# Two mixtures of experts rebuilt on pairs of sequences in 64-row TensorE tiles, in a four-layer float32 network

**Profile.** The page is one execution under the profiler, slowest core; times in us unless marked ns, Lnnn a source line. Parts: engine busy times, 40 slices in busy tenths (PEclk is TensorE's granted clock), DMA queues, the critical chain, the costliest instruction groups (busy, mean ns, idle before and its releaser), DMA issues. The chain is left out here.

```text
span 4766.2 us, 79933 instructions
## 1 busy us (share of the span) xinstructions
PE 3740.7 (78%) x28174; PEld 2273.7 (48%) x28329; DVE 2824.2 (59%) x4913; ACT 1897.8 (40%) x5181; POOL 495.7 (10%) x327
## 2 busy tenths in 40 slices
PE   4940069969999785999999599869998388648998
PEld 4940035548888552555555356543332255343332
DVE  8934566666665564777777666743334666544443
ACT  0100046635555222555555366624443244313333
POOL 4876300000000000011011000000000000000000
PEclk9999999979999576999999799969998699759999
DMA  0001100000000000000000000000000000000000
GB/s 32 13 22 24 26 1 0 0 5 2 0 0 2 2 0 2 1 1 0 0 0 1 5 0 0 10 0 0 0 0 0 3 0 0 9 0 0 0 0 18
DMA packets 32386, 21.51 MB, mean 5 GB/s; under 512 B 26037, under 2 KB 27318, under 8 KB 31864
## 3 DMA queue, kind: packets, MB, share of 16 engines
q0 software_dynamic: 8224, 10.50, 1.1%
q1 hardware_dynamic: 23018, 9.30, 0.8%
q10 hardware_dynamic: 1008, 0.05, 0.0%
HBM read 16.69 MB, written 3.15 MB: 4 GB/s over the span
## 5 line engine op out<-in xcount | busy, mean ns | idle before, releaser
L1951 ACT ACTIVATE l1f_probs<-psum,l1f_top 128x128 f32<-128x128 f32 x1024 | 291.8, 368 | 331.7 <-DVE l1f_top L1759 331.4
L2691 DVE TENSOR_TENSOR mixl2f_scaled<-mixl2f_act_t,psum 128x1024 f32<-128x1024 f32 x128 | 156.3, 1221 | 254.4 <-ACT mixl2f_act_t L2715 252.6
L2691 DVE TENSOR_TENSOR mixl3f_scaled<-mixl3f_act_t,psum 128x1024 f32<-128x1024 f32 x128 | 156.3, 1221 | 253.0 <-ACT mixl3f_act_t L2715 251.2
L2715 ACT ACTIVATE mixl2f_act_t<-psum 128x512 f32<-128x512 f32 x288 | 171.9, 597 | 293.5 <-PE psum L2746 290.1
L2746 PE MATMUL psum<-l2f_xt,l2f_w 128*128 (+1 forms) x576 | 287.1, 621 | 0.0
L2029 PE MATMUL psum<-l1f_keys,l1f_q 128*128 128x512 f32 x512 | 267.9, 605 | 8.2 <-issue 4.9
L2715 ACT ACTIVATE mixl3f_act_t<-psum 128x512 f32<-128x512 f32 x256 | 152.9, 597 | 279.7 <-PE psum L2746 279.7
L2746 PE MATMUL psum<-l3f_xt,l3f_w 128*128 (+1 forms) x512 | 255.2, 621 | 0.0
L1262 PE MATMUL psum<-cellcount_chot,cellcount_rhot 128*128 128x32 bf16 x2048 | 207.5, 284 | 40.1 <-DVE cellcount_chot L1250 38.5
L379 PE MATMUL psum<-ident,last_edge 128*128 128x128 f32 x1 | 0.4, 448 | 296.8 <-PEq L53 296.8
L1759 DVE TENSOR_REDUCE l1f_top<-psum 128x4 f32<-128x512 f32 x256 | 176.6, 690 | 89.9 <-PE psum L2029 81.0
(11 more groups left out here) (750 smaller groups left out, 8520.1 us busy)
## 6 DMA issues: line engine op xcount, KB each, us to landing
tok_rows<-in_L_tok_emb,tok_index POOLq DMA_INDIRECT x128, 2.4
out<-h SPq DMA_DIRECT2D x1, 2048.0 KB
cellkeys_rows<-in_L_attn_edge_index SPq DMA_DIRECT2D x1, 1024.0 KB
cellkeys_cols<-in_L_attn_edge_index SPq DMA_DIRECT2D x1, 1024.0 KB
edge_keys<-cellkeys_key SPq DMA_DIRECT2D x1, 1024.0 KB
h<-in_L_tok_emb,tok_index POOLq DMA_INDIRECT x64, 2.4
cellfind_keys<-edge_keys,cellfind_chunk POOLq DMA_INDIRECT x32, 3.2
cellfind_vals<-in_L_attn_edge_values,cellfind_chunk POOLq DMA_INDIRECT x32, 3.2
```

Source lines behind the costliest of these rows:

```text
L1951: ins = nc.scalar.activation(probs[:, u % 4, h], ps[:, SC + u % 2, h * N:(h + 1) * N], ACT.Exp, bias=top[:, u % 4, h:h + 1])
L2691: vec.tensor_tensor(scaled[:, e % 2], act_t[:, e % 3], bc(ps[:, SPREAD + e % 2, :].rearrange("p (o n) -> p o n", o=1), [P, HC, TOK]), ALU. ...
L2715: nc.scalar.activation(act_t[:, e % 3, c, :], ps[:, HIDDEN + n % HB, :], ACT.Gelu).then_inc(S["active"], 1)
```

**Timings so far.**

- measured, median (lowest to highest): 4770.31 us (4769.52 to 4771.8)
- span of the profiled execution: 4766.2 us
- PE busy: 3740.7 us (78%)
- DVE busy: 2824.2 us (59%)
- ACT busy: 1897.8 us (40%)
- in 3188 to 3640 us (within L2's mixture): PE, DVE, ACT busy, granted clock: 449.35, 169.14, 181.56 of 452 us, 1.00
- in 4304 to 4755 us (L3's mixture): PE, DVE, ACT busy, granted clock: 433.05, 179.97, 172.11 of 451 us, 1.00
- in 4160 to 4304 us (L3's blocks in front of it): PE, DVE, ACT busy, granted clock: 63.74, 71.80, 23.55 of 144 us, 0.50
- one group of L3's mixture (starts 4690.47 and 4718.29 us in the chain of waits): 27.82 us
- Gelu of one hidden chunk on ACT, 128x512: 597 ns, x288 in L2, x256 in L3
- multiply by the share on DVE, 128x1024: 1221 ns, x128 in L2, x128 in L3

**Computes.**

```python
def _L2_ffn_ref(x, Wr, W1s, b1s, W2s, b2s, W1p, b1p, W2p, b2p):   # F = 256, E = 8, K = 2
    shared = gelu(x @ W1s + b1s) @ W2s + b2s
    rw = jax.nn.softmax(x @ Wr, axis=-1)
    topw, topi = jax.lax.top_k(rw, K)
    topw = topw / jnp.sum(topw, axis=-1, keepdims=True)
    mask = jnp.sum(jax.nn.one_hot(topi, E, dtype=topw.dtype) * topw[..., None], axis=-2)
    h = gelu(jnp.einsum('bsd,edf->bsef', x, W1p) + b1p)
    priv = jnp.einsum('bsef,efd->bsed', h, W2p) + b2p
    return shared + jnp.einsum('bsed,bse->bsd', priv, mask)

def _L3_ffn_ref(x, Wr, br, ln_g, ln_b, W1, b1, W2, b2):           # the same, no shared expert
    probs = jax.nn.softmax(xt @ Wr + br, axis=-1)
    top_p, top_idx = jax.lax.top_k(probs, 2)
    weights = top_p / top_p.sum(axis=-1, keepdims=True)
    xn = (xt - mu) * jax.lax.rsqrt(var + LN_EPS)
    xe = xn[None, :, :] * ln_g[:, None, :] + ln_b[:, None, :]
    h = jax.nn.gelu(jnp.einsum('end,edh->enh', xe, W1) + b1[:, None, :], approximate=False)
    y = jnp.einsum('enh,ehd->end', h, W2) + b2[:, None, :]
    ...
h = h + _L2_ffn_ref(_layernorm(h, axis=-1), ...)
h = h + _L3_attn_ref(_layernorm(h, axis=-1), ...)
h = h + _L3_ffn_ref(_layernorm(h, axis=-1), ...)
```

**Modification.**

`mix_pairs` takes the place of `mix_experts`. Tokens stay channel-major, but two sequences share a column: one on partitions 0 to 63, the other on 64 to 127, with no row of ones. `w1` is loaded into both halves. A hidden chunk is two matmuls with 64 rows and 128 columns at row tiles 0 and 64, for 512 tokens each, into two banks; the spread and the share of `b2` do the same. The tile is 8 sequences (1024 tokens), so the loop of 16 groups becomes 8, written out. `b1` is added by ScalarE's activation (`bias=`), which takes 128x1024 at a time; VectorE multiplies in place, one chunk of both halves at a time, and the output is four matmuls instead of two. The spread has one pair of banks instead of two single ones. Both halves of PSUM's output are copied (one by VectorE, one by ScalarE) and turned back.

In front, `pair_front_parts` normalises, turns and routes eight sequences at once, in the block that centres and loads, with a router matrix of 16 columns; `share_parts` is `route` with the split of the shares in three bfloat16 parts and their turn behind it, once for all tokens. In L3 the second layer norm is no longer computed from the data: the tokens are already centred, and its variance is taken from the first one's sum of squares (`k.sqsum`), folded into `rstd`, while the logits are multiplied by the inner root. `inner_center` and the second turn are gone. The weights are loaded by 15 DMAs with the router's own ones ahead.

```diff
+def pair_front_parts(k, s, xt, router, ps, LG, TU):
+    nc = k.nc
+    xs = s.sb("xs", [P, 2, GROUP, P])
+    names = "pair_normed pair_made pair_kept routed".split()
+    S = {n: s.sem(n) for n in names}
+    def on_vector(dve):
+        for i in range(PGROUPS):
+            if i >= 2:
+                dve.wait_ge(S["pair_made"], i - 1)
+            g = slice(8 * i, 8 * i + 8)
+            nc.vector.tensor_tensor(xs[:, i % 2].rearrange("p m (z d) -> p (m z) d", z=2), k.xc[:, g, :],
+                                    bc(k.rstd[:, g, :], [P, 8, D]), ALU.mult).then_inc(S["pair_normed"], 1)
+    def on_scalar(act):
+        for i in range(PGROUPS):
+            act.wait_ge(S["pair_made"], i + 1)
+            nc.scalar.copy(xt[:, GROUP * i:GROUP * i + GROUP, :], ps[:, TU + i % 2, :].rearrange("p (m n) -> p m n", m=GROUP)).then_inc(S["pair_kept"], 1)
+    def on_tensor(pe):
+        def routes(i):
+            pe.wait_ge(S["pair_kept"], i + 1)
+            for m in range(GROUP * i, GROUP * i + GROUP):
+                ins = nc.tensor.matmul(ps[:, LG, m * 16:m * 16 + 16], xt[:, m, :], router[:], start=True, stop=True)
+            ins.then_inc(S["routed"], 1)
+        for i in range(PGROUPS):
+            pe.wait_ge(S["pair_normed"], i + 1)
+            if i >= 2:
+                pe.wait_ge(S["pair_kept"], i - 1)
+            for b in range(GROUP):
+                ins = nc.tensor.transpose(ps[:, TU + i % 2, b * N:(b + 1) * N], xs[:, i % 2, b, :], k.ident[:])
+            ins.then_inc(S["pair_made"], 1)
+            if i >= 1:
+                routes(i - 1)
+        routes(PGROUPS - 1)
+    return on_vector, on_scalar, on_tensor, S["routed"]
+def share_parts(k, tag, logits, parts_t):
+    nc = k.nc
+    E, PARTS = 8, 3
+    with Scope(nc, f"share{tag}") as s:
+        shape = [P, SEQS, E]
...
+        parts = s.sb("parts", [P, PAIRS2, 2, D], BF16)
+        identb = s.sb("identb", [P, P], BF16)
+        flat = s.ps("turned", [P, 2, 8, P], BF16)
+        step, shifted, exped, made, ready, turned, kept = (s.sem(n) for n in "step shifted exped made ready turned kept".split())
+        block = s.block()
+        @block.gpsimd
+        def _(pool):
+            nc.gpsimd.iota(weight[:, 0, :], [[-1, E]], E, 0, allow_small_or_imprecise_dtypes=True).then_inc(made, 1)
+            nc.gpsimd.memset(parts[:], 0.0).then_inc(made, 1)
+        @block.scalar
+        def _(act):
+            act.wait_ge(shifted, 1)
+            nc.scalar.activation(prob[:], prob[:], ACT.Exp).then_inc(exped, 1)
+            for i in range(PAIRS2 // 8):
+                act.wait_ge(turned, i + 1)
+                nc.scalar.copy(parts_t[:, 8 * i:8 * i + 8, :], flat[:, i % 2]).then_inc(kept, 1)
+        @block.tensor
+        def _(pe):
+            pe.wait_ge(ready, 1)
+            for i in range(PAIRS2 // 8):
+                if i >= 2:
+                    pe.wait_ge(kept, i - 1)
+                for b in range(8):
+                    ins = nc.tensor.transpose(flat[:, i % 2, b], parts[:, 8 * i + b].rearrange("p z c -> p (z c)"), identb[:])
+                ins.then_inc(turned, 1)
+        @block.vector
+        def _(dve):
+            vec = nc.vector
+            link = Link(dve, step)
+            link(vec.tensor_copy(identb[:], k.ident[:]))
...
+            part = [parts[:].rearrange("p m z c -> p (m z) c")[:, :, n * E:(n + 1) * E] for n in range(PARTS)]
+            link(vec.tensor_copy(part[0], prob[:]))
+            link(vec.tensor_tensor(prob[:], prob[:], part[0], ALU.subtract))
+            link(vec.tensor_copy(part[1], prob[:]))
+            link(vec.tensor_tensor(prob[:], prob[:], part[1], ALU.subtract))
+            link(vec.tensor_copy(part[2], prob[:]))
+            vec.sem_inc(ready, 1)
+def mix_pairs(k, tag, xt, parts_t, w1, w2, b1, b2x, shared):
+    nc = k.nc
+    HC, E, PARTS = 2, 8, 3
+    ALL = E + (1 if shared else 0)
+    NH = ALL * HC
+    with Scope(nc, f"mix{tag}") as s:
+        pick_f = s.sb("pick_f", [P, E, P])
+        pick = s.sb("pick", [P, E, P], BF16)
+        b2rest = s.sb("b2rest", [P, D])
+        b2_parts = s.sb("b2_parts", [P, 2, 2, D], BF16)
+        halves = s.sb("halves", [P, D])
+        act_t = s.sb("act_t", [P, 3, HC, 2, TOK])
+        y_t = s.sb("y_t", [P, 2, TOK])
+        ps = s.ps("ps", [P, 8, 512])
+        names = "step picked ready hidden active spread scaled output y_ready back added apart".split()
+        S = {n: s.sem(n) for n in names}
+        block = s.block()
+        HIDDEN, SPREAD, Y = 0, 4, 6
+        @block.gpsimd
+        def _(pool):
+            link = Link(pool, S["picked"])
+            link(nc.gpsimd.memset(pick_f[:], 0.0))
+            for z in range(2):
+                for n in range(PARTS):
+                    link(nc.gpsimd.affine_select(out=pick_f[:], in_=pick_f[:], compare_op=ALU.not_equal, fill=1.0,
+                                                 base=-(D * z + n * E), pattern=[[-1, E], [0, P]], channel_multiplier=1))
+        @block.vector
+        def _(dve):
+            vec = nc.vector
+            link = Link(dve, S["step"])
...
+            def keep(t):
+                g = slice(8 * t, 8 * t + 8)
+                dve.wait_ge(S["back"], t + 1)
+                vec.tensor_tensor(k.h[:, g, :], k.h[:, g, :], ps[:, Y, :].rearrange("p (b d) -> p b d", b=8), ALU.add).then_inc(S["added"], 1)
+            for t in range(PGROUPS):
+                for e in range(E):
+                    dve.wait_ge(S["spread"], E * t + e + 1)
+                    for c in range(HC):
+                        dve.wait_ge(S["active"], NH * t + HC * e + c + 1)
+                        a = act_t[:, (ALL * t + e) % 3, c]
+                        vec.tensor_tensor(a, a, ps[:, SPREAD:SPREAD + 2, :], ALU.mult).then_inc(S["scaled"], 1)
+                    if e == 0 and t > 0:
+                        keep(t - 1)
+                dve.wait_ge(S["output"], ALL * t + ALL)
+                vec.tensor_copy(y_t[:, 0], ps[:, Y, :]).then_inc(S["y_ready"], 1)
+            keep(PGROUPS - 1)
+        @block.scalar
+        def _(act):
+            for t in range(PGROUPS):
+                for e in range(ALL):
+                    for c in range(HC):
+                        act.wait_ge(S["hidden"], NH * t + HC * e + c + 1)
+                        if ALL * t + e >= 3 and c == 0:
+                            act.wait_ge(S["output"], ALL * t + e - 2)
+                        nc.scalar.activation(act_t[:, (ALL * t + e) % 3, c], ps[:, HIDDEN + 2 * c:HIDDEN + 2 * c + 2, :], ACT.Gelu,
+                                             bias=b1[:, e, c:c + 1]).then_inc(S["active"], 1)
+                act.wait_ge(S["output"], ALL * t + ALL)
+                nc.scalar.copy(y_t[:, 1], ps[:, Y + 1, :]).then_inc(S["y_ready"], 1)
+        @block.tensor
+        def _(pe):
+            mm = nc.tensor.matmul
+            pe.wait_ge(S["ready"], 1)
+            lo = (slice(0, D), slice(D, P))
+            def back(t):
+                pe.wait_ge(S["y_ready"], 2 * t + 2)
+                for b in range(GROUP):
+                    for z in range(2):
+                        ins = mm(ps[:, Y, (2 * b + z) * D:(2 * b + z + 1) * D], y_t[:, z, b * N:(b + 1) * N], halves[:], start=True, stop=True)
+                ins.then_inc(S["back"], 1)
+            def tokens(buf, t, z):
+                return buf[lo[z], GROUP * t:GROUP * t + GROUP, :].rearrange("p m n -> p (m n)")
+            def hidden(t, e):
+                for c in range(HC):
+                    n = NH * t + HC * e + c
+                    if n >= 2:
+                        pe.wait_ge(S["active"], n - 1)
+                    for z in range(2):
+                        ins = mm(ps[:, HIDDEN + 2 * c + z, :], w1[lo[z], e, c * P:(c + 1) * P], tokens(xt, t, z),
+                                 start=True, stop=True, tile_position=(D * z, 0))
+                    ins.then_inc(S["hidden"], 1)
+            def spread(t, e):
+                if E * t + e >= 1:
+                    pe.wait_ge(S["scaled"], HC * (E * t + e))
+                for z in range(2):
+                    ins = mm(ps[:, SPREAD + z, :], pick[lo[z], e, :], tokens(parts_t, t, z), start=True, stop=True, tile_position=(D * z, 0))
+                ins.then_inc(S["spread"], 1)
+            def shares_of_b2(t):
+                if t > 0:
+                    pe.wait_ge(S["added"], t)
+                for n in range(2):
+                    for z in range(2):
+                        mm(ps[:, Y + z, :], b2_parts[lo[z], n].rearrange("p c d -> p (c d)"), tokens(parts_t, t, z),
+                           start=(n == 0), stop=False, skip_group_check=True, tile_position=(D * z, 0))
+            def output(t, e):
+                if e < E:
+                    pe.wait_ge(S["scaled"], HC * (E * t + e + 1))
+                else:
+                    pe.wait_ge(S["active"], NH * t + NH)
+                for z in range(2):
+                    for c in range(HC):
```

(160 more changed lines are left out.)

268 lines of the change are left out of this document (30 added, 238 removed).

**After the run.** Change in run time: -9.3%.

The changed kernel takes 4325.54 us (median of 4 runs, 4323.26 to 4327.59), against 4770.87 us for the kernel before on the same chips: a ratio of 0.9068 with a 95% interval of 0.9055 to 0.9081, so 445 us less. The profiled execution spans 4325.9 us (4766.2 before).

What follows compares the result with a forecast made beforehand. TensorE was taken to bound both mixtures. Savings of 160 (L3), 165 (L2) and 85 us (in front) made 410, so 4770 became 4360, stated as 4370 for possible longer gaps; the range allowed 3.9 to 4.5 us per expert.

Steps and rivals of the forecast that it cites:

- An expert of 4.0 us: Mixtures: 1024 tokens take 1.7 hidden, 0.2 spread, 2.0 output, about 4.0 us against 6.28; VectorE and ScalarE stay under TensorE.
- 16 records of 64*64 tiles within 0.46 us: Profile before: records of 218 ns median lying within 0.46 us, the example of overlap hoped for from 64-row tiles.
- A tile of 35.5 us: L3's mixture: eight sequences take 8 x 4.0 plus about 3.5 for turning back, b2 and waiting, against twice 27.8.
- 160 and 165 us saved in the mixtures: Eight tiles save about 160 us in L3's mixture and about 165 in L2's, which has a ninth expert.
- 25 us saved in each pass that turns and routes: In front of each mixture: pairs halve transposes and router products, saving about 25 us of a 52 us pass.
- 55 us from the inner norm and the second turn: In front of L3: dropping the second pass of turns and the inner mean and variance saves an estimated 55 us.
- 20 given back: Extra turn of the shares, six GpSimd selections and later bias products cost about 20 us in all.
- 85 forecast: Saving in front of both mixtures together, after the costs given back: 85 us.
- The sum: Whole kernel: 160 + 165 + 85 = 410 us saved, 4770 to 4360, stated as 4370 us.
- longer breaks between row and column tiles: Mixtures: gaps between row and column tiles may lengthen, so 4370 us was stated in place of 4360.
- Row tiles in turn: Rival in the mixtures: row tiles do not overlap, 5.8 us an expert per 1024 tokens, near 4600 us; no chance given.
- The slower side: Mixtures: row tiles in turn, ten matmuls each paying 0.18 us drain, 7.4 us an expert, about 4835 us; no chance given.

Runs made afterwards that it cites:

- tile by tile: Changed kernel with an expert's hidden products reordered, both chunks in the lower row tile, then both in the upper, after one wait for both previous Gelus: 4372.11 us.

**Why the prediction was right, and where its sizes were off.**

**The main cause.** The time fell from 4770.9 to 4325.5 us because two 64-row matmuls in different row tiles of TensorE ran in the time of one, in two mixtures that TensorE bounds. An expert on 1024 tokens went from 6.28 to 4.00 us. With the hidden products alone made over all 128 rows again, the kernel took 4576.2 us and an expert 5.82: the two mixtures took 242 us more, over half of the 445 us, and that much hangs on the row tiles of the hidden products. Another 103 us were saved in front of the mixtures, and the rest, some 92 us in them, has no run of its own; the spread, whose two halves also sit in row tiles, is part of it. The Trainium skill, "TensorE: Matmul & The Clock Gate", section "The mechanism", says that matmuls in different tiles of the array run at the same time; by that rule, the trace agrees, with eight records in 1.99 us in tiles and in 3.70 without.

**An expert of 4.0 us, with VectorE and ScalarE below it.** Right: 4.00 us. Its ground was weaker than the result: 16 records of 64*64 tiles within 0.46 us do not show an overlap of tiles by themselves, since records overlap without tiles too. A row of the same timeline of the kernel before does, beside it: 16 records of as many columns in full 128*128 tiles took 1.90 us.

```profile
1105.87 1.90 PE L982 MATMUL psum<-l0f_z_t,l0f_pair_map 128*128 128x64 f32 x16
```

The hidden products and the spread cost what they did for half the tokens, and the output is paid twice (1.87 us). VectorE's two multiplies (2.35 us) and ScalarE's two Gelus (2.12 us) stay under it, but only in this order. With the spread issued behind the output the kernel took 4417.5 us and TensorE waited 95.8 us for VectorE; with the output issued at once it took 4684.6 us, 6.67 us an expert. Row tiles give TensorE less to do for the same work of VectorE, and the order is what keeps that gain; the prediction took the order as given and did not price it.

**A tile of 35.5 us, 160 and 165 us saved in the mixtures.** Right in kind: one tile of L3 takes 35.17 us (from 4129.60 to 4164.77 us, the starts of VectorE's last multiplies of two tiles in the chain of waits), and the mixtures save 162.5 and 171.6 us, 334 instead of 325. Most of the difference is in L2, whose tile takes 38.0 us, where nine experts of 4.0 and the same 3.5 would be 39.5.

**25 us saved in each pass that turns and routes.** Mis-sized, and the largest miss: 33.2 us in L3 (54.2 to 21.0) and 34.2 in L2 (55.1 to 20.9). The forecast halved the whole round of 6.55 us, as TensorE's work halves. The work did halve, from 43.0 us of records in the pass to 20.3. But before, TensorE also stood idle for 10 of 53 us, about 1.2 us in each round while VectorE normalised the next one, and these waits went altogether: the new block normalises ahead and puts the transposes of the next eight sequences between the router products, so that a round takes 2.45 us and not 3.3. The new pass takes 0.39 of the old time and not 0.5.

**55 us from the inner norm and the second turn, 20 given back.** Near: 54.2 us became 2.1, so 52 saved; given back were some 17 us over both mixtures (the 75.3 us saved in front of L3 are 33.2 + 52.1 less 10.0, the 27.4 in front of L2 are 34.2 less 6.8). The fronts together saved 102.7 us against 85 forecast.

**The sum.** 4370 us was forecast and 4325.5 measured, inside the stated range. With an expert at the 4.00 us of the forecast, the 45 us between them lie outside the expert's steady step. In the profiled spans 440 us were saved, against 400 in the forecast: 9 more in the mixtures, 18 more in front, 10 that had been put on top for longer breaks between row and column tiles, which did not come, and 3 in L3's attention, which are no part of the change.

**The rivals.** Row tiles in turn were priced at 5.8 us an expert and a time near 4600. Their overlap is shown, and taking it from the hidden products alone brought 5.82 us and 4576 us. The slower side was priced at 7.4 us an expert and 4835 us; by its own terms, 5.8 and ten times 0.18, it is 7.6. No run shows a drain of 0.18 us paid by every matmul: the breaks between row and column tiles stayed what they were (0.31 us from spread to output, before and after).

**What to carry to other kernels.**

Where a matmul's contraction is 64 deep and TensorE bounds the stage, put two independent halves of the work on partitions 0 to 63 and 64 to 127 and give each its row tile: the pair costs what one cost, and the matmuls with 128 rows are what is left to pay. Then look at the engine behind TensorE first, for its slack has shrunk by the same amount: issue early what lets it start (here the share's spread), issue one step late what waits for it (the output), and put the signal that it waits for on the earliest matmul in the order of issue. Price a front of short passes by its waits as well as by the work of the busiest engine: the work halved here, and the waits went altogether.

**What the runs showed of the hardware.**

- Two products queued for the lower row tile did not hold back two for the upper one: four took 1.99 us tile by tile as well as in pairs. The signals kept the order of issue, though: the Gelu of the first chunk began 2.03 us behind the first product instead of 1.17. The Trainium skill, "TensorE: Matmul & The Clock Gate", section "The mechanism", says that matmuls both start and end in program order. The order of the signals agrees with that for the ends. For the starts the measurement differs, and decides: 0.1 us behind the first start two records were under way, though the second product in issue order was for the same tile. Three slots of 0.86 us in turn would also be 2.6 us, and 1.82 us behind the first product the next work had begun.
- A cast on VectorE stood still beside GpSimd. The same cast of the identity to bfloat16, 128x128, took 228 ns before, with GpSimd idle, and 3649 ns after, while GpSimd filled 128x4096 bfloat16 for 3.52 us; in L2 it was 226 ns and 3273 ns. In both the cast ended 0.07 us behind the fill. That is 6.5 us of the two shares' blocks. These are the rows of before, and the timeline of L2 after:

```profile
L2656 DVE CAST mixl2f_identb<-ident x1: 226/226/226, 3184.4 to 3184.4; 128x128 bf16<-128x128 f32 x1
L2656 DVE CAST mixl3f_identb<-ident x1: 228/228/228, 4300.8 to 4300.8; 128x128 bf16<-128x128 f32 x1
...
3125.68 3.51 POOL L1218 MEMSET sharel2f_parts<- 128x4096 bf16 x1
3125.99 3.27 DVE L1242 CAST sharel2f_identb<-ident 128x128 bf16<-128x128 f32 x1 [1.38 <-PEq L53]
```

  The Trainium skill, "GPSIMD Engine Reference", section "1. Specifications", says that GpSimd shares its SBUF interfaces with VectorE and contends with some of VectorE's instructions; by that rule, the trace agrees. That the fill is the cause was not tried in a run of its own.
- Both fronts have a granted clock of 0.50 to 0.52, which is the lower of TensorE's two levels (1.2 GHz), and both mixtures 0.97 to 1.00. A TensorE that is busy all the time did not have the higher one by that alone: in the new pass that turns and routes, with transposes of 128 columns and router products of 16, its records cover 20.26 of 20.30 us, and the clock stayed at 0.50. So the halved work of that pass was still paid at the lower level. The first hidden group of L3's mixture, after TensorE had stood idle for 11.1 us, took 3.78 us, against 1.99 in the middle of it.
